# Feed-forward residual: where the bias and x are added on h, and which buffer takes the products of the first slices

### Which function is being tuned?

```python
def _block(x, ...):
    ...
    x = attn @ wo + bo + res
    res = x
    h = _ln(x, ln2_g, ln2_b)
    h = jax.nn.gelu(h @ wfc + bfc, approximate=True)      # 512 -> 2048
    return h @ wproj + bproj + res                        # 2048 -> 512
...
h = h + _block(_layernorm(h), ...)                        # h: stream before the block
h = h + _L0_ffn_ref(_layernorm(h, axis=-1), ...)          # the stage behind it
```

### What was edited?

VectorE adds the down products of slices 0 to 6 on `x` instead of `h`, and only those of slice 7 on `h`. In the first slice GpSimd has the powers alone. When all 16 tiles have their product of slice 0, it adds the bias on the 16 tiles of `h`; when a group has its product of slice 6 on `x`, it adds the four tiles of `x` on `h`. VectorE waits for a tile's addition before it adds the product of slice 7 there. The number of additions on each engine stays the same.

```diff
--- before.py
+++ after.py
@@ -612,11 +612,12 @@
     aT_made, aT_cut, aT_rest = k.sem("ff_aT_made"), k.sem("ff_aT_cut"), k.sem("ff_aT_rest")
     cut, cut_rest, bias_ready = k.sem("ff_cut"), k.sem("ff_cut_rest"), k.sem("ff_bias_ready")
     fc_mm, gelu_done, hid_cut, hid_rest = k.sem("fc_mm"), k.sem("gelu_done"), k.sem("ff_hid_cut"), k.sem("ff_hid_rest")
-    proj_mm, h_done = k.sem("proj_mm"), k.sem("ff_h_done")
+    proj_mm, sum_done = k.sem("proj_mm"), k.sem("ff_sum_done")
     pool_own, summed = k.sem("ff_pool"), k.sem("ff_summed")
     CONSTS = 16 * 4
     WAVE = 2 * GROUPS
     CUT_AT = 1
+    LAST = (SLICES - 1) * GROUPS
 
     def fc_weights(q, w, i, c):
 
@@ -670,25 +671,17 @@
         @block.gpsimd
         def _(pool):
             pool.memset(zeros[:, :, :], 0.0).then_inc(zeros_made, 1)
-            steps = Steps(pool, pool_own)
+            for g in range(GROUPS - 1):
+                norm_gpsimd(pool, k, norm, g)
             pool.wait_ge(consts_in, CONSTS)
-
-            def residuals(g, passed):
-
-                for j in range(GT):
-                    steps.note(pool.tensor_tensor(tile(h, g, j), tile(h, g, j), tile(x, g, j), ALU.add))
-                steps.settle(passed)
-                for j in range(GT):
-                    steps.note(pool.tensor_tensor(tile(h, g, j), tile(h, g, j), bproj_rows[:, :], ALU.add))
-                steps.settle()
-                pool.sem_inc(summed, 1)
-
-            norm_gpsimd(pool, k, norm, 0)
-            residuals(0, norm.passed)
-            with steps.loop(GROUPS - 2, 2 * GT) as i:
-                norm_gpsimd(pool, k, norm, i + 1)
-                residuals(i + 1, norm.passed)
-            residuals(GROUPS - 1, norm.passed)
+            pool.wait_ge(sum_done, GROUPS * GT)
+            for t in range(TILES):
+                pool.tensor_tensor(h[:, t, :], h[:, t, :], bproj_rows[:, :], ALU.add).then_inc(pool_own, 1)
+            for g in range(GROUPS):
+                pool.wait_ge(pool_own, (g + 1) * GT)
+                pool.wait_ge(sum_done, (LAST + g - GROUPS + 1) * GT)
+                for t in range(g * GT, (g + 1) * GT):
+                    pool.tensor_tensor(h[:, t, :], h[:, t, :], x[:, t, :], ALU.add).then_inc(summed, 1)
             norm_gpsimd(pool, k, ahead, 0)
 
         @block.vector
@@ -721,8 +714,12 @@
             def accumulate(n, m, tiles=range(GT)):
                 for j in tiles:
                     v.wait_ge(proj_mm, n * GT + (j + 1))
-                    t = h[:, (m % GROUPS) * GT + j, :]
-                    v.tensor_tensor(t, ps_p[j % 2][:, :], t, ALU.add).then_inc(h_done, 1)
+                    at = (m % GROUPS) * GT + j
+                    t = x[:, at, :]
+                    if isinstance(n, int) and n >= LAST:
+                        v.wait_ge(summed, at + 1)
+                        t = h[:, at, :]
+                    v.tensor_tensor(t, ps_p[j % 2][:, :], t, ALU.add).then_inc(sum_done, 1)
 
             def step(i, m, first):
                 n = i * WAVE + m
@@ -734,8 +731,6 @@
                     rest_of_hidden(n, m, 1)
                     rest_of_turned(m + 1, (0, 1))
                 if not first or m > 0:
-                    if first and m <= GROUPS:
-                        v.wait_ge(summed, m)
                     accumulate(n - 1, m - 1, range(1))
                     if not prepare:
                         rest_of_hidden(n, m, 1)
@@ -746,7 +741,7 @@
                     rest_of_weights(*cuts(i, m))
                 if not first and isinstance(i, int) and m == -2:
                     v.wait_ge(t_ready, GROUPS * KC)
-                    v.wait_ge(h_done, ((SLICES - 1) * GROUPS + 1) * GT)
+                    v.wait_ge(sum_done, ((SLICES - 1) * GROUPS + 1) * GT)
                     normalise_ahead(v, steps, ahead, k, h)
 
             v.sem_inc(a_ready, 1)
@@ -830,7 +825,7 @@
                 pe.wait_ge(hid_rest, (n + 1) * SC)
                 for j in range(GT):
                     if not isinstance(n, int) or n * GT + j - 1 > 0:
-                        pe.wait_ge(h_done, n * GT + j - 1)
+                        pe.wait_ge(sum_done, n * GT + j - 1)
                     for c in range(SC):
                         for p, (t, w) in enumerate(PASSES):
                             mm = pe.matmul(ps_p[j % 2][:, :], gT[m % 2][t][:, c, j * P:(j + 1) * P],
```

### What did one profiled run look like?

How to read it: one execution, slowest core, us unless ns; L and a number is a source line. 1 busy time by engine, 2 the same in 40 slices (tenths; PEclk the granted TensorE clock), 3 DMA queues, 4 the chain that set the end, 5 groups by cost and what they waited for, 6 DMA issues and landing times. The chain is left out here.

```text
span 2157.1 us, 28104 instructions
## 1 busy us (share of the span) xinstructions
PE 1845.6 (86%) x9288; PEld 1507.2 (70%) x9288; DVE 1068.3 (50%) x1932; ACT 629.0 (29%) x1215; POOL 570.0 (26%) x557
## 2 busy tenths in 40 slices
PE   2998899768999997998979999999994799747991
PEld 2666666447888884676769999999994677626880
DVE  5676574574444446344223333333333787574554
ACT  2435443442222323311112222222222333332331
POOL 5400100043000000004735554644203620003542
PEclk9798988979999998999989999999997899868995
DMA  4200000190100003104664454554323520334446
GB/s 133 79 0 0 0 0 1 42 389 37 40 20 19 0 0 122 59 1 138 233 195 150 149 162 155 168 155 127 120 74 107 163 72 0 117 117 155 136 131 253
DMA packets 91500, 216.86 MB, mean 101 GB/s; under 512 B 12416, under 2 KB 15872, under 8 KB 90112
## 3 DMA queue, kind: packets, MB, share of 16 engines
q1 hardware_dynamic: 49600, 111.57, 15.1%
q0 software_dynamic: 19040, 62.41, 8.9%
q10 hardware_dynamic: 22752, 41.43, 6.3%
HBM read 134.36 MB, written 81.00 MB: 100 GB/s over the span
## 5 line engine op out<-in xcount | busy, mean ns | idle before, releaser
L1755 PE MATMUL m0e_ps_u<-m0e_up,m0e_rowsT 128*128 x632 | 212.6, 336 | 3.3 <-DVE m0e_rowsT_rest L1694 3.0
L1755 PE MATMUL m0e_ps_u<-m0e_up_rest,m0e_rowsT 128*128 x632 | 204.4, 323 | 0.0
L1755 PE MATMUL m0e_ps_u<-m0e_up,m0e_rowsT_rest 128*128 x632 | 203.5, 322 | 0.0
L1701 DVE TENSOR_TENSOR m0e_hid<-m0e_ps_u,m0e_act_up 128x352 f32<-128x352 f32 x79 | 41.4, 524 | 239.8 <-ACT m0e_act_up L1652 239.8
L725 DVE TENSOR_TENSOR h<-ps_p,h 128x512 f32<-128x512 f32 x128 | 88.5, 691 | 105.0 <-PE ps_p L836 103.0
L140 POOL TENSOR_TENSOR norm_rstd<-norm_var_eps,minus_half 128x4 f32<-128x4 f32 x21 | 21.4, 1021 | 394.2 <-DVE norm_var_eps L104 270.6
L1755 PEld LDWEIGHTS m0e_ps_u<-m0e_up,m0e_rowsT 128*128 128x128 f32 x632 | 119.2, 189 | 7.3 <-issue 4.2
L1755 PEld LDWEIGHTS m0e_ps_u<-m0e_up,m0e_rowsT_rest 128*128 128x128 f32 x632 | 119.8, 190 | 0.0
L1755 PEld LDWEIGHTS m0e_ps_u<-m0e_up_rest,m0e_rowsT 128*128 128x128 f32 x632 | 119.3, 189 | 0.0
L1652 ACT ACTIVATE m0e_act_up<-m0e_ps_u 128x352 f32<-128x352 f32 x79 | 36.7, 465 | 263.7 <-PE m0e_ps_u L1755 263.7
L823 PE MATMUL ps_f<-ff_aT,ff_part 128*128 128x512 f32 x256 | 102.1, 399 | 13.1 <-DVE ff_aT_rest L706 8.2
(11 more groups left out here) (363 smaller groups left out, 4761.5 us busy)
## 6 DMA issues: line engine op xcount, KB each, us to landing
m0e_raw<-in_m_up SPq DMA_DIRECT2D x64, 352.0 KB, 5.6
m0e_rows<-m_sorted ACTq DMA_DIRECT2D x79, 256.0 KB, 3.0
m_result<-m0e_y ACTq DMA_DIRECT2D x79, 256.0 KB, 3.2
m_sorted<-ff_zeros SPq DMA_DIRECT2D x9, 2048.0 KB, 18.4
m0e_raw<-in_m_down SPq DMA_DIRECT2D x48, 256.0 KB, 2.7
ff_raw<-in_ff SPq DMA_DIRECT2D x8, 1024.0 KB, 6.0
m_rows<-a SPq DMA_DIRECT2D x8, 1024.0 KB, 5.6
m_y<-m_result SPq DMA_DIRECT2D x16, 512.0 KB, 10.7
```

The costliest lines, as they stand in the source:

```text
L1701: v.tensor_tensor(hid[b % 2][:, 0:MID0], ps_u[b % 2][:, 1, 0:MID0], act_up[b % 2][:, :], ALU.mult)\
L1755: mm = pe.matmul(ps_u[b % 2][:, side, 0:MID0], rowsT[b % 2][x][:, c, :], up[w][:, bass.ds(i, 1), c, side * MID0:(side + 1) * MID0] .rearra ...
```

### How fast was the old version?

| What | Value |
|---|---|
| median of 3 runs | 2160.23 us (2158.46 to 2160.46) |
| profiled execution: own time, span | 2158.95 us, 2157.1 us |
| feed-forward: first preparation to last addition on h | about 421.6 to 825.5 us of the span |
| TensorE busy over the whole span | 1845.6 us (86%) |
| VectorE busy over the whole span | 1068.3 us (50%) |
| GpSimd busy over the whole span | 570.0 us (26%) |
| GpSimd h<-h,x (L679), 16 times | 1257 to 1477 ns each, first at 441.5 us, last start 498.4 us |
| GpSimd h<-h,bproj_rows (L682), 16 times | 1263 to 1304 ns each, first at 447.2 us, last start 503.5 us |
| VectorE h<-ps_p,h (L725), 128 times | 678 to 694 ns each |

### What was predicted before the run?

Matmuls were taken to bound the time from wave 4, preparation of the next group the first slice. At most 8.1 us of capped gains plus 1 us of clock made 9 us, giving 2151.2 us, range 2147.5 to 2155.5.

### What happened to the run time?

The kernel now needs 0.51% less time.

| | before | after |
|---|---|---|
| median | 2160.23 us | 2148.07 us |
| ratio (95% interval) | | 0.9949 (0.9934 to 0.9963) |
| span of the profiled execution | 2157.1 us | 2146.9 us |

The change made the kernel 0.51% faster (0.37 to 0.66%), by the ratio 11 us. The profiled spans differ by 10.2 us.

A forecast was written before the change was run, and what follows sets the result against it.

The forecast's parts named there:

- What bounds the stage: Matmuls bound the time from wave 4 on; in the first slice TensorE waits for the next group's preparation.
- 3.8 us too much, three times: First slice: VectorE's four normalising instructions take 5.75 us beside GpSimd's additions, 1.92 us with GpSimd idle.
- Not all of it comes back: First slice: ScalarE must first finish the wave's hidden part, capping gains at 1.9, 2.4 and 3.8 us, together 8.1.
- The clock, sized as 1 us of gain: First slice: TensorE idles less, so its granted clock, 0.66 there, should be higher for a few matmuls; 1 us more.
- The later additions cost nothing: Behind the first slice: GpSimd's moved additions fall where VectorE has over half its time free; nothing should reach TensorE.
- the strongest way to the other side: Later additions slow VectorE's weights and hidden parts until TensorE waits, over 9 us, about 2165 us; slower given 0.03.
- The sum: Whole kernel: capped gains of 8.1 us plus 1 us of clock, 9 us passing to the end; 2151.2 us.

### Why was the prediction right?

**Main cause.** GpSimd's additions ran beside VectorE's four normalising instructions in the first slice and made them three times as long, with TensorE waiting for their result, 12.0 us in all. The change moved them away and left 3.0 us of that wait. With only that overlap removed from the kernel before, products still on h, the kernel took 2151.96 us (ratio 0.9961, 0.9949 to 0.9974), against 0.9949 (0.9934 to 0.9963) for the whole change. The two intervals overlap. With only that overlap put back into the changed kernel it took 2159.98 us (ratio to before 1.0001, 0.9991 to 1.0010).

**What bounds the stage.** The feed-forward runs in 32 waves, one for each of four groups of tiles in each of eight slices. The forecast took the matmuls as the bound from wave 4 on and the preparation of the next group as the bound in the first slice. Both held: the 316.5 us behind the first slice are the same within 0.01 us in both traces, and all of the 9.7 us of the stage came from the three prepared groups.

**3.8 us too much, three times.** This excess of the four instructions was read from two rows of the kernel before, 5.75 us beside GpSimd and 1.92 us without. After the change it is 1.92 us in all three groups. With two additions beside each group instead of four it was 3.85 us, so the excess goes with the number of additions. The Trainium skill, "SBUF — State Buffer", section "Who interferes with whom", states that GpSimd shares a pair of SBUF ports with VectorE and that a `tensor_scalar` in its two-port mode takes them as an exclusive lock; the traces agree on who contends, as eight GpSimd fills of a free buffer, put beside two of the normalisations in place of additions, also held them up, though they only write. On how long they differ: a lock for one fill would be about 0.5 us, and beside a train of eight fills one normalising instruction took 3.99 us instead of 0.54.

**Not all of it comes back.** The forecast capped each gain by ScalarE's idle time before its first instruction on the new group: at most 1.9, 2.4 and 3.8 us, 8.1 in all. From the start of the normalisation to that instruction the traces before and after give 6.50 and 4.35 us, 6.81 and 5.40, 6.90 and 2.97: gains of 2.15, 1.41 and 3.93 us, 7.5 in all. The cap is what kept the first two gains well under 3.8 us, though the first and the third came out 0.2 and 0.1 us above their bounds. The second, 2.4 us, was the step that missed, by 1 us: ScalarE had to finish a gelu that began 4.22 us behind the start of the normalisation instead of 3.16.

**The clock, sized as 1 us of gain.** The forecast reasoned that TensorE idles less and is therefore granted a higher clock. The size was near, the reason is not borne out. Two stretches of 10 us, each from the first matmul of a wave (length, busy time of five engines, granted clock, DMA share, GB/s). First the wave after group 1 and the wave after group 3 before the change:

```profile
454.79:464.79 10.00, 7.31 (x24) 5.61 (x24) 8.69 (x14) 2.50 (x4) 6.67 (x6) 0.83 1.04 388
...
501.59:511.59 10.00, 10.00 (x37) 8.09 (x38) 1.86 (x3) 2.50 (x4) 3.18 (x3) 0.83 0.00 0
```

and the same two with it:

```profile
451.01:461.01 10.00, 10.00 (x37) 8.11 (x38) 5.78 (x15) 2.83 (x5) 1.01 (x1) 0.72 1.04 395
...
492.35:502.35 10.00, 10.00 (x44) 8.30 (x45) 2.83 (x5) 2.50 (x4) 0.00 (x0) 1.00 0.00 0
```

After group 1 the granted clock was lower with the change (0.72 against 0.83), that is, more matmuls ran at the lower of the two levels, 1.2 GHz. From the wave's first matmul to its second gelu took 8.39 us instead of 7.35, a loss of 1.04 us; it is the late gelu named above. After group 3 it was the reverse, 1.00 against 0.83, and the same stretch of work took 5.77 us instead of 7.39, a gain of 1.62 us. Another 0.5 us came back at the last four transposes of group 1, at 1.00 against 0.50 of full speed; first before, then with the change:

```profile
451.49 1.11 PE L808 MATMUL ff_ps_a<-ident,a 128*128 128x128 f32 x4 [0.15 <-DVE ff_aT_rest L706]
```

```profile
448.17 0.66 PE L803 MATMUL ff_ps_a<-ident,a 128*128 128x128 f32 x4 [0.61 <-DVE ff_aT_rest L699]
```

Together that is 1.1 us of gain.

Across the runs the clock does not follow this idle time. TensorE's idle time before the transposes of group 3, and the wave behind them:

| Kernel | idle before | granted clock, first 10 us of the wave | first matmul to second gelu |
|---|---|---|---|
| before | 6.81 | 0.83 | 7.39 |
| changed, overlap put back | 5.18 | 0.69 | 8.65 |
| changed, two additions beside each group | 4.94 | 1.00 | 5.82 |
| before, overlap taken away | 3.04 | 1.00 | 5.78 |
| changed | 3.03 | 1.00 | 5.77 |
| changed, fills beside groups 1 and 2 | 1.42 | 0.83 | 7.37 |

The rows of the first, the fifth and the last of these:

```profile
489.46 1.97 PE L808 MATMUL ff_ps_a<-ident,a 128*128 128x128 f32 x8 [6.81 <-DVE a L107]
```

```profile
480.29 1.82 PE L803 MATMUL ff_ps_a<-ident,a 128*128 128x128 f32 x8 [3.03 <-DVE a L107]
```

```profile
481.39 1.09 PE L809 MATMUL ff_ps_a<-ident,a 128*128 128x128 f32 x8 [1.42 <-DVE a L107]
```

The kernel with the least idle time there had a slow wave, and the one with 5.18 us a slower wave than the one with 6.81. After group 1, too, the kernel with the overlap put back took 8.41 us at 0.72, though its normalisation was as long as before the change, where the same stretch took 7.35 at 0.83. So neither the 1.04 us lost nor the 1.62 us won is shown to come from the change. Each kernel has one trace, and what sets the clock of these waves stays open; the effect of the overlap as a whole rests on the medians, of five executions with the change, six with the overlap taken away and ten with it put back.

**The later additions cost nothing.** The forecast expected that the additions, once moved behind the first slice, never reach TensorE. They do slow VectorE, but where it has time. Beside the bias additions the two subtractions on the weights took 3.97 us instead of 2.36:

```profile
525.32 0.69 DVE L722 TENSOR_TENSOR x<-ps_p,x 128x512 f32<-128x512 f32 x1 [0.67 <-PE ps_p L831]
525.93 3.97 DVE L706 TENSOR_TENSOR ff_part_rest<-ff_raw,ff_part 128x1024 fp32r<-128x1024 f32 x2
529.82 0.68 DVE L711 TENSOR_TENSOR gT_rest<-ps_f,gT 128x512 fp32r<-128x512 f32 x1
```

The addition from PSUM above them (first row) kept its 0.69 us beside the same GpSimd work. TensorE was busy 50.00 of 50 us at full clock there, so the strongest way to the other side, VectorE slowed until TensorE waits, opened but led nowhere. It was also priced loosely: the forecast gave it as more than 9 us and about 2165 us, and from 2151.2 us that takes 14. The same section of the Trainium skill says that a VectorE instruction with two SBUF inputs contends with a GpSimd instruction that reads SBUF and that one with at most one SBUF input outside the two-port modes does not; both rows agree.

**The sum.** Forecast 9 us and 2151.2 us; the stage gave 9.7 us and the median 2148.07 us, inside the range near its lower end. The 9.7 us are 7.5 us up to ScalarE's first instruction on each group, which already hold the 1.04 us lost, and 2.2 us behind it (0.48, 0.18 and 1.54 for the three groups), nearly all of it the 1.62 and 0.5 us at the higher clock. That the sum came within 1 us is in part luck: the second group gave 1 us less than its cap, and the stretches at the higher clock gave 2.1 us instead of 1. The remaining 0.5 us between the spans is the sum of 1.17 us ahead of the stage's first landmark and -0.67 us behind its last, in code that the change does not touch, and the runs put that first landmark anywhere from 440.2 to 442.1 us. The rest up to the 12.2 us between the medians was not traced to any instruction.

### What carries over to other kernels?

Before moving work to GpSimd because it is idle, look in the timeline for what VectorE does beside it: one-input instructions from SBUF to SBUF went from 0.54 to 1.48 us each here, while those with a PSUM operand stayed at 0.69 us, and single subtractions with two SBUF inputs went from 1.22 to as much as 2.32 us. If such an instruction lies in a chain that TensorE waits for, one wait that starts GpSimd behind it is worth nearly all of a larger rearrangement (9.25 of 9.70 us here), and the price of a gap on TensorE is to be capped by what the other engines still have to do in it, with the clock of the next wave as a term of 1 to 2 us of either sign, which the idle time before it did not foretell here.

### What did the runs show that was not expected?

A train of eight fills by GpSimd, 0.48 us apart, held one VectorE instruction for 3.99 us in the first group, until the train was over; in the second group the same train was itself slower (4.96 us instead of 3.85) and the four VectorE instructions took 3.42 us. So the same pair of trains came out in two ways, and what decides between them stays open. Additions behaved more evenly: each of them cost the normalisation 0.96 us.
